# Draining GpSimd's queue once per expert, and norming block 3 before block 4's sums in the last expert

### What is the reference?

```python
x = _layernorm(x + attention(x))
...
tokens = x.reshape(-1, 256)                      # 4096 tokens
probs = softmax(tokens @ gate_w.T)
expert_idx = argmax(probs)                       # one expert a token
capacity = ceil(1.25 * 4096 / 8)                 # 640
dispatch = einsum('tec,td->ecd', sec_mask, tokens)
h = relu(einsum('ecd,edh->ech', dispatch, w1) + b1[:, None, :])
expert_out = einsum('ech,ehd->ecd', h, w2) + b2[:, None, :]
ans = einsum('tec,ecd->td', combine_weights, expert_out)
x = _layernorm(x + ans)
```

### What was edited?

In VectorE's program, for the last expert only, `norm` of block 3 comes before `combine` of block 4 and no longer after it. In GpSimd's program a `drain` stands before the first expert, and after each expert but the last a wait for the landing of that expert's scatters (the semaphore `sent`), followed by a `drain`.

```diff
@@ -1554,8 +1554,10 @@
             dve.wait_ge(sent[i], 16 + 16 * NBLK * (uses - 1))
             nc.vector.tensor_copy(token[i][:], xe[i][:, :, TOKEN]).then_inc(token_ready, 1)
             for blk in range(NBLK):
+                if last and blk == NBLK - 1:
+                    norm(e, i, blk - 1)
                 combine(e, i, blk)
-                if blk:
+                if blk and not (last and blk == NBLK - 1):
                     norm(e, i, blk - 1)
                 if blk == 1 and not last:
                     cut_rows(e + 1, 1 - i, TURNS_AFTER[0])
@@ -1598,10 +1600,17 @@
                     fin[i][:, blk, :], None, bounds_check=B * T - 1, oob_is_err=False,
                 ).then_inc(sent[i], 16)
 
+        def clear_queue(e, i):
+            pool.wait_ge(sent[i], 16 + 16 * NBLK * (e // 2 + 1))
+            pool.drain()
+
+        pool.drain()
         for k in range(0, E // 2 - 1):
             for i in range(2):
                 expert(2 * k + i, i)
+                clear_queue(2 * k + i, i)
         expert(E - 2, 0)
+        clear_queue(E - 2, 0)
         expert(E - 1, 1)
         for i in range(2):
             pool.wait_ge(sent[i], 16 + 16 * NBLK * (E // 2))
```

### What does the profiler show before the change?

How to read it: one execution, slowest core, us unless ns; L and a number is a source line. 1 busy time by engine, 2 the same in 40 slices (tenths; PEclk the granted TensorE clock), 3 DMA queues, 4 the chain that set the end, 5 groups by cost and what they waited for, 6 DMA issues and landing times. The chain is left out here.

```text
span 1316.4 us, 21801 instructions
## 1 busy us (share of the span) xinstructions
PE 1221.1 (93%) x7525; PEld 596.2 (45%) x7525; DVE 1111.1 (84%) x2620; ACT 767.4 (58%) x1096; POOL 253.5 (19%) x375
## 2 busy tenths in 40 slices
PE   7997899999999999999999999999967479999995
PEld 4552233333333333323333333333245279999995
DVE  4999899899899899988998998999059858888885
ACT  3552166666666676667677666667835635444541
POOL 2435001201201201201112112011123401111211
PEclk9996599999999999999999999999987789999998
DMA  5685252212112122122122121031148633333320
GB/s 178 177 212 139 39 60 54 59 40 54 49 50 54 35 64 54 32 66 55 33 65 53 35 65 30 10 106 40 30 122 253 213 113 100 113 106 113 124 92 16
DMA packets 99933, 108.64 MB, mean 83 GB/s; under 512 B 18668, under 2 KB 88687, under 8 KB 99824
## 3 DMA queue, kind: packets, MB, share of 16 engines
q1 hardware_dynamic: 96208, 98.79, 28.4%
q0 software_dynamic: 3616, 8.47, 1.8%
HBM read 72.92 MB, written 40.26 MB: 86 GB/s over the span
## 5 line engine op out<-in xcount | busy, mean ns | idle before, releaser
L638 ACT ACTIVATE probs<-scores 128x1024 f32<-128x1024 f32 (+3 forms) x640 | 539.3, 896 | 294.8 <-PE scores L475 294.3
L747 DVE TENSOR_REDUCE part_max<-ring 128x1 f32<-128x512 f32 x768 | 478.5, 683 | 25.0 <-PE ring L515 24.6
L515 PE MATMUL ring<-k_stack,q_stack 96*128 96x512 bf16 (+3 forms) x1280 | 402.1, 363 | 6.4 <-DVE scratch L729 0.9
L475 PE MATMUL scores<-q_stack,k_stack 99*128 99x512 bf16 (+3 forms) x1280 | 339.9, 350 | 10.3 <-DMA q_stack<-max_rows 7.8
L495 PE MATMUL out_p<-probs,v_s 128*17 128x512 f32 (+3 forms) x2560 | 296.2, 535 | 0.5 <-POOL probs L814 0.3
L515 PEld LDWEIGHTS ring<-k_stack,q_stack 96*128 96x128 bf16 x1280 | 114.2, 97 | 305.2 <-DVE part_max L747 147.0
L741 DVE CUSTOM_DVE_ANT_0 scratch<-ring,mask_s 128x384 f32<-128x384 f32 (+2 forms) x384 | 196.5, 554 | 34.8 <-PE ring L515 31.7
L475 PEld LDWEIGHTS scores<-q_stack,k_stack 99*128 99x128 bf16 x1280 | 112.8, 98 | 185.2 <-issue 57.9
L814 POOL TENSOR_SCALAR_AFFINE_SELECT probs<-probs 128x512 f32<-128x512 f32 x128 | 81.1, 634 | 396.7 <-ACT probs L638 380.6
L1432 PE MATMUL psY<-w_hi,h_hi 128*128 128x256 f32 x320 | 91.4, 286 | 0.0
L1434 PE MATMUL psY<-w_hi,h_lo 128*128 128x256 f32 x320 | 90.3, 282 | 0.0
(11 more groups left out here) (136 smaller groups left out, 1262.1 us busy)
## 6 DMA issues: line engine op xcount, KB each, us to landing
w_whole<-w SPq DMA_DIRECT2D x16, 1024.0 KB, 7.4
q_stack<-pieces_d SPq DMA_DIRECT2D x192, 64.0 KB, 2.9
k_stack<-pieces_d SPq DMA_DIRECT2D x168, 64.0 KB, 3.0
o_d<-o_s SPq DMA_DIRECT2D x32, 256.0 KB, 2.4
slots_d<-no_row SPq DMA_DIRECT2D x8, 650.0 KB, 6.3
xe<-slots_d SPq DMA_DIRECT2D x7, 650.0 KB, 4.5
xin<-x SPq DMA_DIRECT2D x8, 512.0 KB, 4.8
pieces_d<-hi SPq DMA_DIRECT2D x32, 128.0 KB, 3.4
```

The costliest lines, as they stand in the source:

```text
L475: last = nc.tensor.matmul(scores[p][:, hh, off:CHUNK], k_stack[i][0:KROWS, kb // TPC, j, kb % TPC * P:(kb % TPC + 1) * P], q_stack[i][0:KR ...
L515: last = nc.tensor.matmul(slot[:, h * w:(h + 1) * w], q_stack[i][0:SROWS, qt // TPC, j + h, qt % TPC * P:(qt % TPC + 1) * P], k_stack[i][0 ...
L638: nc.scalar.activation(probs[n % NPROB][:, 2 * p:2 * p + 2, off:CHUNK], scores[p][:, :, off:CHUNK], ACT.Exp, scale=SCALE).then_inc(exp_don ...
L747: nc.vector.tensor_reduce(part_max[:, qt, j, t:t + 1], ring[m % 3][:, 0:w], axis=AX.X, op=ALU.max).then_inc(ring_read, 1)
```

### How long did it take before?

| | us |
|---|---|
| median of 3 runs | 1312.67 |
| lowest, highest | 1312.29, 1313.72 |
| the profiled execution's own time | 1318.13 |
| its span in the trace | 1316.4 |

### Faster or slower?

The edit saved 0.55% of the run time.

The kernel now takes 1306.69 us (median of 5 runs, 1305.06 to 1307.48), beside 1313.48 us for the kernel before in 5 runs (1312.29 to 1315.44): 6.79 us less, ratio 0.9945 with the 95% interval 0.993 to 0.9959, which is 5.4 to 9.2 us. That is outside the forecast range on the fast side, and twice the forecast gain of 3.4 us.

What follows compares the result with a forecast made beforehand. TensorE was taken to set the last expert's pace, followed by a serial tail of VectorE, GpSimd stores, landing and program end. Gains of 0.8 + 2.6 = 3.4 us gave 1309.3 us, range 1307.4 to 1312.4.

Steps and rivals of the forecast that it cites:

- The norm's order: Last expert's tail: block 3's norm fits VectorE's idle 0.69 us before block 4's sums, so the last store starts 0.8 us sooner.
- The drains stay hidden: New GpSimd drains fall in idle time: 31.72 us before expert 0's first store, 17.06 us between experts.
- The size of the settling: Program end: settling most of GpSimd's roughly 77 transfers earlier removes 0 to 3.6 us, entered as 2.6 us.
- 6.4 us without work: Program end: last rows home at 1310.0 us, span 1316.4 us, so 6.4 us have no work in them.
- the remaining 3.9 us: Program end: the other 3.9 us taken for GpSimd settling its roughly 77 transfers; inferred, named by no row.
- the 2.5 us: Attention stage's end: 2.5 us from its last two stores over (960.15) to the next stage (962.66), without GpSimd transfers.
- the median 2.6: Last store: issued at 1307.44 us, assumed to land after the median 2.6 us, at 1310.0 us.
- the share of the transfers taken as left over: Program end: six or seven eighths of GpSimd's roughly 77 transfers would be settled earlier, the rest left for the end.
- The discount: In the sum, the drains' gain of 3.6 us at the program's end was cut to 2.6 us.
- The strongest way to a slower kernel: GpSimd drains outlast their gaps, or each costs a fixed time the path sees; kernel ends near 1316 us.

### Why the prediction named the right mechanism and half of its size

**The main cause.** The end of the program pays for every transfer that GpSimd has issued since its last drain. The kernel issues 77 of them from GpSimd: 32 scatters of the gate, 40 stores of the experts, and 5 primers, single rows sent ahead at the start of the two stages. The time from the start of the last store to the span's end, in eight traces:

| transfers issued since the last drain | kernels | us from the last store's start to the end |
|---|---|---|
| 77 | before; norm's order alone; waits without drains | 8.96; 8.95; 8.96 |
| 40 | one drain ahead of expert 0 | 5.93 |
| 20 | one drain after expert 3 | 4.3 |
| 5 | the change; drains alone; one drain after expert 6 | 2.99; 3.01; 3.04 |

Read from the pages, that is 0.087 us a transfer from 5 to 20 and 0.082 from 20 to 40 and from 40 to 77; the first figure carries most of the rounding. The traces keep the spans finer than the pages print them: 1303.43, 1304.35, 1307.96 and 1316.36 us for the change, one drain after expert 3, one drain ahead of expert 0 and the kernel before. With these the times are 3.02, 4.25, 5.89 and 8.92 us, and the price is 0.082 us a transfer in all three stretches. So 72 transfers fewer shorten the end by 5.9 to 6.0 us, and it does not matter whether one drain or eight took them, nor whether they were the gate's scatters or the experts' stores. With the drains alone the ratio was 0.9941 (0.9921 to 0.9961), with the norm's order alone 0.9991 (0.9975 to 1.0008), and with the waits kept and the drains taken out 0.9991 (0.9975 to 1.0006): it takes the drains, and the waits alone do nothing. That the end contains such a settling is read from how the tail follows the count; no record in a trace bears its name.

**The norm's order, forecast 0.8 us: right.** The prediction said that block 3's norm fits into VectorE's idle 0.69 us before block 4's first sum, and that the last store then starts 0.86 us after its own norm. From TensorE's last matmul to the last store it is 4.64 us before and 3.84 us after, 0.80 us less, with or without the drains. Block 4's first sum starts 0.32 us after the last matmul's start in both kernels (1303.12 - 1302.80 and 1296.89 - 1296.57), so it is not delayed; VectorE's idle time before it falls from 0.69 to 0.16 us. The timed runs can't resolve 0.8 us in 1314 by themselves; the traces do. The wait before the last store stays tied to its `fin` row: the store starts 1300.41 - (1299.14 + 0.41) = 0.86 us after it, as forecast.

**The drains stay hidden, forecast so: right.** GpSimd's gap before the first store of the last expert is 17.06 us in the kernel before, in the changed one, and with all 72 transfers left to one drain there. The gap before expert 0's first store, which holds the first drain, is 31.72 us before and 32.17 us after, and 31.5 to 32.4 us in all eight traces with no order by drains. From the expert stage's first primer to the start of TensorE's last matmul it is 246.6 us before and 247.3 us after, and 246.4 to 247.6 us in the eight traces, again with no order by drains.

**The size of the settling, forecast 2.6 us: wrong, it is 5.97 us** (5.90 by the finer spans)**.** The prediction took the last rows to be home 2.6 us after their issue, which left 6.4 us without work, took 2.5 us of these for the normal price of an ending, and let at most 3.6 of the remaining 3.9 us go. The step that failed is the 2.5 us. They were counted at the end of the attention stage, from 960.15 us, where its last two stores were taken to be over, to the next stage's start at 962.66 us. But 960.15 us is where the *issue* of the last store ends. That row of the kernel before had two issues merged; alone, the last one stands so, with its landing:

```profile
959.82 0.32 SPq L336 DMA_DIRECT2D o_d<-o_s  x1
...
DMA to landing us min/median/max: 2.0/2.0/2.0
```

The store landed 2.0 us after its issue, at 961.82 us, so only 0.8 us lie between that landing and the next stage. The DMA view of 958.66 to 962.66 us (0.1 us a slice) says the same: bytes move until 961.5 us, and 1.2 us follow.

```profile
DMA  0000000000000000000289999951000000000000
GB/s 0 0 0 0 0 0 0 0 0 0 0 0 0 0 0 0 0 0 0 102 328 348 389 389 430 410 205 21 0 0 0 0 0 0 0 0 0 0 0 0
```

The changed kernel's end is alike: 1.2 us after its last byte, and 1303.4 - (1300.41 + 2.1) = 0.9 us after its last landing. At the price above, 0.4 of these 0.9 us belong to the five transfers still unsettled. So the end of a stage before GpSimd's first transfer was a fair measure to within some 0.4 us, and its reading counted a landing twice, once in the 2.6 us and once more in the 2.5.

The other terms were off by less. The last store landed after 2.1 us, not the median 2.6, so 1316.4 - (1307.44 + 2.1) = 6.9 us and not 6.4 were without work; less 0.8, that is 6.0 us, and the gain was 5.97. From 2.6 to 6.0 us the forecast lacked 1.7 us by the ending, 0.5 by the landing, 0.3 by the share of the transfers taken as left over and 1.0 by a discount (each rounded). (The Trainium skill, "DMA: Bandwidth & Descriptors", section "Anatomy of one DMA — SWDGE (gpsimd) path", gives a transfer of GpSimd a fixed cost of about 2.0 us beside its bytes. The last store, which moves hardly any bytes, agrees with 2.1 us; the median of 2.6 us is that of stores that mostly carry rows.)

**The discount.** The prediction then cut 3.6 us to 2.6, with no more of a reason than that the settling was inferred. A cause that either holds or doesn't is better told as two cases: here 0.8 us without it, and 0.8 us and the whole 3.6 us with it. A point between the cases describes neither, and the measured 6.79 us is beyond even the second, because of the 2.5 us.

**The strongest way to a slower kernel** was a drain that outlasts its gap, or a fixed price for each. Neither shows: eight drains and one drain gave the same tail, 2.99 and 3.04 us, and the same gap.

What stays open is what the 0.082 us are spent on. The Trainium skill, "PSUM — Partial Sum Buffer", section "Engine vs sequencer instructions", says that a drain waits for the engine to go fully idle. By that alone a drain on a GpSimd that has long been at rest would find nothing to do, and an earlier one would take nothing off the end; the runs show that each transfer leaves something behind that the next drain takes away, also when its landing has been waited for. The same skill's "DMA: Bandwidth & Descriptors", section "SWDGE vs HWDGE vs iDMA", says that GpSimd's software writes the descriptors of its transfers into rings. Bookkeeping of such rings would fit a price by the transfer; it was not isolated. No run has a drain after an expert without the wait in front of it. The drain ahead of expert 0 is a hint: it directly follows two primers whose landing nothing had waited for, and if it had left these two, the prices of the three stretches would be 0.082, 0.075 and 0.087 us instead of one and the same.

### What carries over to other kernels?

Where GpSimd issues many transfers, look at the stretch behind the last byte moved: here 7.3 us of silence, of which 0.082 us for each of 72 earlier transfers could be moved. One drain late in the program, in a gap in which GpSimd waits anyway, takes them off the end as well as a drain in every round. And when a pause elsewhere serves as the measure of a normal ending, count both from the landing of the last transfer or from the last byte in the DMA slices: a row of a DMA-issuing engine ends with the issue, here 1.7 us before the landing, and a merged row (`x2`) hides where its last part starts.

### What did the runs show of the hardware?

- The end of the program grew by 0.082 us for each transfer that GpSimd had issued since its last drain (0.087 in one stretch by the rounded spans), linearly from 5 to 77.
- The price seems to go by the transfer, not by its rows or packets. Five of the 77 were transfers of one row (the primers). The 37 transfers ahead of expert 0, which include them, cost 8.92 - 5.89 = 3.03 us, 0.082 us each, the same as 20 stores of 128 slots, 5.89 - 4.25 = 1.64 us. A scatter or store is 48 packets on queue q0 and a primer 32, so by packets the 37 (1696, where 20 stores are 960) would have cost 1.64 x 1696 / 960 = 2.90 us, and by rows 1.64 x 32 / 20 = 2.62 us.
- The program's end and a stage's end without such transfers both come 0.8 to 0.9 us after the last landing and 1.2 us after the last byte.
- A wait for the landing of the same transfers took nothing off (8.96 us with seven such waits and no drain).
- One drain over 72 transfers fitted in a 17.06 us gap without moving the store behind it.
